# Low parts of the widened values: one operation of 1024 columns for two chunks

### What does this kernel compute?

```python
x = emb_table[source]                          # 4 x 512 tokens, 256 wide
for i in range(6):
    heads = einsum('bld,hkd->blhk', x, Wq[i]).reshape(Bx, L, Dm)
    z1 = heads @ Wo[i].T
    a1 = _layernorm(z1 + x, ln1_w[i], ln1_b[i])
    h = relu(a1 @ ff_w1[i].T + ff_b1[i])       # 256 -> 1024, the widened values
    z2 = h @ ff_w2[i].T + ff_b2[i]             # 1024 -> 256
    x = _layernorm(z2 + a1, ln2_w[i], ln2_b[i])
...                                            # attention, then experts
```

### Which lines change?

Where `low_h` made one subtraction of 512 columns for each chunk, it makes one of 1024 columns for two neighbouring chunks. It waits until the high part of the second of the two is there, and counts the semaphore for the matmuls up by two when it is done. The values, the buffers, the order of the work and the other engines' programs stay as they are.

```diff
             def low_h(n, chunks):
-                for c in chunks:
-                    low(hh_ok, n * FC + (c + 1), hTr[:, c, :], hTh[:, c, :], hTl[:, c, :], h_split)
+                for c in chunks[::2]:
+                    dve.wait_ge(hh_ok, n * FC + (c + 2))
+                    dve.tensor_tensor(hTl[:, c:c + 2, :], hTr[:, c:c + 2, :], hTh[:, c:c + 2, :], ALU.subtract).then_inc(h_split, 2)
```

### Where does the old version spend its time?

How to read it: one execution, slowest core, us unless ns; L and a number is a source line. 1 busy time by engine, 2 the same in 40 slices (tenths; PEclk the granted TensorE clock), 3 DMA queues, 4 the chain that set the end, 5 groups by cost and what they waited for, 6 DMA issues and landing times.

```text
span 1380.9 us, 24284 instructions
## 1 busy us (share of the span) xinstructions
PE 1346.6 (98%) x7645; PEld 1184.5 (86%) x7646; DVE 1086.4 (79%) x2164; ACT 764.4 (55%) x1435; POOL 316.9 (23%) x386
## 2 busy tenths in 40 slices
PE   7999999999999999999999999999999999999996
PEld 6888888888888888888888778888888899999996
DVE  5788988978988988888888886877755378777884
ACT  4765776676667666765532665776742333333332
POOL 6000100110010001003168303334405312222222
PEclk9999999999999999999999999999999999999998
DMA  8513212222221312200122422000072677778883
GB/s 237 185 48 119 102 49 79 100 88 78 93 84 58 124 48 87 101 28 28 47 92 108 144 70 88 26 28 23 17 318 101 247 257 248 247 247 249 249 249 97
DMA packets 46404, 168.69 MB, mean 122 GB/s; under 512 B 7024, under 2 KB 26608, under 8 KB 37776
## 3 DMA queue, kind: packets, MB, share of 16 engines
q1 hardware_dynamic: 30048, 116.75, 23.3%
q0 software_dynamic: 16304, 51.28, 13.3%
HBM read 118.96 MB, written 41.17 MB: 116 GB/s over the span
## 4 chain that ended last, share of the span: by engine, by line
PE 88%; DVE 6%; ACT 3%; issue 2%; DMA 1%; POOL 0%; POOLq 0%; ACTq 0%; DVEq 0%
PE pair L808 11%; PE pair L755 10%; PE pair L757 10%; PE pair L756 10%; PE quad L755 7%; PE quad L757 7%; PE quad L756 7%; PE pair L809 5%; PE pair L999 4%; PE quad L790 2%; PE pair L964 2%; PE quad L1119 2%; PE quad L749 1%; PE quad L727 1%; PE quad L792 1%
## 5 line engine op out<-in xcount | busy, mean ns | idle before, releaser
L808 PE MATMUL pair<-w2p,hTh 128*128 128x512 f32 x736 | 263.0, 400 | 0.0
L809 PE MATMUL pair<-w2p,hTl 128*128 128x256 f32 x736 | 205.4, 279 | 0.0
L1671 DVE TENSOR_TENSOR hTl<-hTr,hTh 128x512 fp32r<-128x512 f32 x192 | 127.4, 685 | 52.9 <-ACT hTh L1227 52.9
L808 PEld LDWEIGHTS pair<-w2p,hTh 128*128 128x128 f32 x736 | 138.2, 188 | 30.7
L755 PE MATMUL pair<-aTh,w1h 128*128 128x512 f32 x384 | 150.5, 392 | 4.9 <-DVE w1l L1671 2.9
L757 PE MATMUL pair<-aTh,w1l 128*128 128x512 f32 x384 | 149.7, 390 | 0.0
L756 PE MATMUL pair<-aTl,w1h 128*128 128x512 f32 x384 | 149.4, 389 | 0.0
L1224 ACT ACTIVATE hTr<-pair,colv 128x512 f32<-128x512 f32 x192 | 131.9, 687 | 27.1 <-PE pair L757 25.6
L809 PEld LDWEIGHTS pair<-w2p,hTl 128*128 128x128 f32 x736 | 138.8, 189 | 0.0
L564 POOL DMA_DIRECT2D wg_hi<-ph x22 | 11.9, 542 | 518.7 <-DVE pl L1671 518.7
L1227 ACT ACTIVATE hTh<-hTr 128x512 fp32r<-128x512 f32 x192 | 121.4, 632 | 6.1
(11 more groups left out here) (343 smaller groups left out, 3699.0 us busy)
## 6 DMA issues: line engine op xcount, KB each, us to landing
lo<-wg_lo SPq DMA_DIRECT2D x38, 1408.0 KB, 5.7
px<-in_wgu POOLq DMA_DIRECT2D x22, 448.0 KB, 4.8
wg_hi<-ph POOLq DMA_DIRECT2D x22, 448.0 KB, 2.8
wg_lo<-pl POOLq DMA_DIRECT2D x22, 448.0 KB, 4.2
wgh<-wg_hi SPq DMA_DIRECT2D x7, 1408.0 KB, 14.6
w1r<-in_w1T SPq DMA_DIRECT2D x6, 1024.0 KB, 4.9
w2r<-in_w2T SPq DMA_DIRECT2D x6, 1024.0 KB, 4.9
slots_x<-zero POOLq DMA_DIRECT2D x40, 130.0 KB, 4.8
```

The source lines that it names most:

```text
L808: pe.matmul(pair[half][:, k, :], hTh[:, c, ts], w2p[:, :, c, :], start=(c == 0), stop=False, skip_group_check=True)
L809: mm = pe.matmul(pair[half][:, k, D:2 * D], hTl[:, c, ts], w2h[:, c, :], start=False, stop=(c == FC - 1), skip_group_check=True)
L1671: dve.tensor_tensor(part, whole, high_part, ALU.subtract).then_inc(ok, 1)
```

### How long did it take before?

| | before |
|---|---|
| time, median of 3 runs | 1383.97 us |
| the profiled execution's own time | 1382.47 us |
| its span | 1380.9 us |
| TensorE matmul busy | 1346.6 us (98%) |
| VectorE busy | 1086.4 us (79%) |
| ScalarE busy | 764.4 us (55%) |
| GpSimd busy | 316.9 us (23%) |
| low parts `hTl`, VectorE | 192 operations, 127.4 us busy, 52.9 us idle before them, waiting for ScalarE's `hTh` |
| mean granted clock | 0.993 |

### What was expected?

TensorE was taken as the bound, busy 99.25 of 100 us in the six-layer part. Up to five stops of 0.2 to 0.3 us gave about +1 us, with nothing won elsewhere: 1385.0 us, range 1381.5 to 1388.

### Faster or slower?

Run time stayed within half a per cent, up by 0.37%.

The changed kernel took 1386.28 us in the median of 12 runs (1385.07 to 1389.36). The kernel before, now also with 12 runs, took 1382.08 us (1377.96 to 1385.10). The medians differ by 4.2 us. The ratio of the two kernels is 1.0037, with a 95% interval of 1.0027 to 1.0047, which is 5.1 us; it is not the quotient of the two medians. Either way the kernel is slower by 4 to 5 us, where about 1 us had been forecast. The times of one kernel lie in groups that differ in the execution's mean granted clock, and a median can move by 1 us or more with the number of executions in each.

What follows compares the result with a forecast made beforehand.

Steps and rivals of the forecast that it cites:

- TensorE sets the pace, and less work on VectorE wins nothing: Six-layer part: TensorE busy 99.25 of 100 us, so some 16 us less VectorE work only moves between waits.
- The delay reaches the second weights in a layer's first group: Weights' split behind chunk 3 comes 0.53 us later; TensorE stops 0.2 to 0.3 us, at most five times: about +1 us.
- the low parts of the later chunks come in time: First group of a layer, behind the weights' split: chunks 4 and 5 come just in time, no further stop.
- In the other groups slack takes the delay up: Work behind chunks 3 and 7 starts about 0.53 us later; in most groups products read it microseconds later, no cost.
- VectorE runs ahead at the layer boundaries and ends TensorE's waits there: Strongest case for faster: VectorE's shorter total removes TensorE's few waits at layer boundaries, 1380.5 us; no separate chance given.
- That part follows a wait for ScalarE: Split of the first weights, VectorE's other late piece, sits behind a wait for ScalarE, so nothing is won there.

### Why the prediction got the place and the sign of one cost, and a fifth of the size

The changed kernel is slower by 4.2 us in the medians (1386.28 against 1382.08 us) and by 5.1 us by the ratio of 1.0037 (1.0027 to 1.0047). A pair here is the new operation of 1024 columns, for two of the eight chunks of a group of 512 tokens; a layer has four groups. The main cause is that a pair's operation starts only when its second chunk is there, so that VectorE's later work ends 0.6 us behind TensorE's pace, and TensorE waits for that work at seven points: five stops of 0.4 us in the first groups of layers 2 to 6, and in the last layer one wait longer by 0.7 to 0.8 us and one by 0.6 us. In the two traces of kernels with all 96 pairs in which TensorE's clock did not fall, TensorE lost 3.5 us between 38 and 740 us, about their sum. For the rest, 0.7 to 1.7 us, falls of TensorE's clock behind the longest of these stops are the likely cause: one cost 1.6 us in the trace of the changed kernel. How many executions had such a fall is not known, but the 8 of its 12 runs with a mean granted clock of 0.993 have a median of 1386.18 us, where 6 of 35 runs of before at the same clock have 1382.98: 3.2 us at equal clock, which is about what the stops alone cost. With single operations put back at those seven points and 82 of the 96 pairs kept, the kernel took 1379.61 us beside 1381.49 us for the kernel before, and TensorE kept the pace of before through all six layers.

**TensorE sets the pace, and less work on VectorE wins nothing: right.** VectorE's busy time fell by 7.5 us, and its idle time ahead of these operations rose from 52.9 to 75.3 us. The saving was put at 16 us, from 691 and 1218 ns; the low parts' busy time fell by 10.5 us (127.4 to 116.9), since small operations in a row had overlapped. Neither figure was on the path.

**The delay reaches the second weights in a layer's first group: right in place, too small in size.** It was put at 0.2 to 0.3 us for each of five layers, about 1 us. The stops were 0.4 us, 2.2 us in the changed kernel's trace, and 1.9 us in that of a kernel with pairs in these places alone, which took 1383.35 us beside 1381.49. That the low parts of the later chunks come in time held: from one set of transposes to the next the first groups grew by 0.4 to 0.5 us, mostly the stop itself. The weights' low part ended 0.57 us later against TensorE's pace, a little more than the 0.53 forecast. The larger error was the slack. The forecast let TensorE begin as soon as the low part ended; in the changed kernel it begins 0.14 us after that (478.54 against 476.11 + 2.29), so that the slack of before was 0.18 us and not the 0.32 us between the end at 476.09 and TensorE's start at 476.41.

**In the other groups slack takes the delay up: wrong, and the step that failed.** The forecast put the delay behind the second half of a group's chunks at nothing in all groups. That holds where a mixing product for a later group stands between a group's second product and the next group's first. In the last layer's third group none is left. There VectorE's statistics, ScalarE's square root and its operands behind it, and VectorE's low part lead straight to TensorE, which was already waiting 1.27 us in the kernel before: a wait in the trace that had no slack to give. It became 2.08 us, and with pairs in that group alone 1.9 us; measured by TensorE's starts on both sides of the stop, 0.63 to 0.72 us more were lost there in the five traces with pairs in this place, and 0.09 to 0.12 us in two others without. In the last group the same delay runs to the normalised tokens of the attention stage, and that wait went from 0.7 to 1.3 us; it stayed at 0.7 where that group had single operations. These two terms, 1.3 us by the starts and 1.4 us by the waits, were left out of the sum.

**The granted clock: not thought of.** Behind the stop of 2.08 us the changed kernel's trace has the granted clock at 0.50, 1.2 GHz, and 1.6 us go there; behind the stop of 1.27 us of before, and of 1.5 us in two other kernels with single operations there, it is 1.00, 2.4 GHz. The Trainium skill, TensorE: Matmul & The Clock Gate, section "What's actually happening", says that a monitor of TensorE's recent activity lets through either half or all of its clock; the two levels in these traces agree. With the stop filled by 14 idle transposes the clock stayed at 1.00 and the kernel took 1384.71 us, 1.0023 of before instead of 1.0037, though no needed matmul could start earlier. But the two intervals overlap, and a second trace of the unaltered changed kernel, with a stop of 1.9 us, had no fall either. A kernel with the five stops of the first groups taken away and the stop of 2.1 us kept had the fall again and took 1384.24 us beside 1381.80. What speaks for the stop in the executions without a trace is their mean clock: 0.996 or more in 2 of 40 runs of kernels with the lengthened stop, and in 25 of 75 of kernels without it. How many of them fell behind the stop itself is open, and so is how the stop bears on later falls: both traces with the fall have another near 1021 us, which no other trace has. A fall near 1003 us is in the trace of before too (0.66 over 1000 to 1010 us); the changed kernel's second trace was without it, and about 2.8 us that TensorE lagged at 740 us were gone at the end (2.96 us there, 0.2 us in the span).

**VectorE runs ahead at the layer boundaries and ends TensorE's waits there: it did not.** This was the rival, at 1380.5 us. The four waits for the first weights' low part are 2.9 us in both kernels. That part follows a wait for ScalarE, as forecast: near 458 us of the trace before, VectorE waits 0.73 us for ScalarE's `aTr` ahead of it. At the same place of the changed kernel this wait is gone, and with it the delay: `aTl` and `w1l` start 1.72 us later than before, which is what TensorE already lagged there.

**The range and the chances.** The time lay in the range of 1381.5 to 1388. That owes something to luck: the forecast of 1385.0 us stood on the first three runs of before, whose median was 1.9 us high (1383.97 against 1382.08 us with 12), while the change itself was put at a fifth to a quarter of what it was. In the ratio, a change within 0.3% was given 0.92 and a slower one 0.05, and it was 0.37% slower. The sum was worked out for one place and taken as the whole; three places and the clock had to be in it.

### What carries over to other kernels?

Merging two small operations on an engine with time to spare saved nothing here, and it moves the first half's result and all that is queued behind it to the second half's time. Before merging, look for the points where the slower engine already makes the pacing one wait (here 1.27 and 0.7 us in the list of waits): there the delay was paid in full (0.6 us for a delay of 0.57). Here these points lay in the last groups of the loop, where work for later groups drops out. If the merge is wanted for other reasons, it can be kept where slack is (82 of 96 pairs cost nothing here); a stop of TensorE of 2 us may be worth filling with idle transposes, though the gain seen here (1.0023 against 1.0037) is not clear of the noise.

### What did the runs show of the hardware?

Operations of VectorE in a row overlap: four of 512 columns took 2.49 us together in the kernel before, 0.60 us from one start to the next at 0.69 us each, and two of 1024 took 2.35 us, 1.13 us apart. So merging two queued ones saved 0.07 us, not the 0.16 us that the durations promise (2 x 691 - 1218 ns). The duration itself follows the Trainium skill's VectorE: DVE Perf Modes, section "The TRN2 errata", which gives (N + 151)/0.96 ns for a subtraction of N columns: as an estimate by that formula 691 and 1224 ns, and the medians in the traces are 691 and 1225, which agrees.

The low part `aTl` of 1024 columns took 1.22 us in 22 of its 24 operations, but 2.64 to 3.35 us in the last layer's second group and 2.55 to 2.57 us in its third, in all kernels, while GpSimd made `hres` from two inputs in SBUF (2.4 to 3.3 us an operation). The Trainium skill's SBUF — State Buffer, section "Who interferes with whom", says that a VectorE instruction with two SBUF inputs contends with a GpSimd instruction that reads SBUF; the traces agree. In the third group it adds 1.3 us to the very chain that holds TensorE up there, before the change as well; that the chain would be shorter without it is argued and not shown, as no run took it away.

The mean granted clock of an execution sorts its time: among 35 runs of the kernel before, those at 0.996 and more have a median of 1379.05 us, those at 0.993 and 0.994 one of 1381.93 us. Kernels that differ by 2 us can be told apart within such a group sooner than by the medians of all their runs.
